# First weight and activation tiles fetched and split in halves, and the adapter's steps moved behind T3 in a Strassen LoRA layer

**Profiler page.** How to read it: one execution, slowest core, us unless ns; L and a number is a source line. 1 busy time by engine, 2 the same in 40 slices (tenths; PEclk the granted TensorE clock), 3 DMA queues, 4 the chain that set the end, 5 groups by cost and what they waited for, 6 DMA issues and landing times.

```text
span 179.6 us, 2290 instructions
## 1 busy us (share of the span) xinstructions
PE 174.7 (97%) x852; PEld 137.8 (77%) x852; DVE 117.4 (65%) x151; ACT 73.2 (41%) x99; POOL 24.8 (14%) x28
## 2 busy tenths in 40 slices
PE   7999999999999999999999999999999999999992
PEld 5786786667886887888888778768788888888881
DVE  4777999999999999922381257099990275620023
ACT  3318529406529499252422021750520735326000
POOL 1074348284020000000003200000000000000000
PEclk9999999999999999999999999999999999999999
DMA  6899992462003060998068200015000000604106
GB/s 173 292 395 386 390 387 87 172 209 91 0 0 117 0 231 8 277 331 317 9 232 248 108 0 0 4 47 187 2 0 0 4 0 0 235 0 175 62 0 234
DMA packets 12779, 24.28 MB, mean 135 GB/s; under 512 B 1760, under 2 KB 1760, under 8 KB 12768
## 3 DMA queue, kind: packets, MB, share of 16 engines
q1 hardware_dynamic: 11808, 20.98, 33.4%
q0 software_dynamic: 960, 3.15, 5.0%
HBM read 15.74 MB, written 8.39 MB: 134 GB/s over the span
## 4 chain that ended last, share of the span: by engine, by line
PE 66%; DVE 19%; issue 5%; DMA 3%; ACT 3%; POOL 2%; SPq 1%; DVEq 0%; ACTq 0%
PE g L723 12%; PE g L719 12%; PE g L727 12%; PE h L719 8%; PE h L727 8%; PE h L723 8%; DVE x_lo L506 4%; DVE hq L583 3%; DMA w_raw<-w 3%; DVE w_lo L495 2%; PE h L732 2%; DVE w_raw L513 1%; DVE x_sb L547 1%; DVE fa L598 1%; DVE w_raw L518 1%
## 5 line engine op out<-in xcount | busy, mean ns | idle before, releaser
L332 ACT ACTIVATE x_hi<-x_sb 128x1024 fp32r<-128x1024 f32 (+1 forms) x32 | 30.3, 950 | 49.1 <-PE h L719 12.1
L506 DVE TENSOR_TENSOR x_lo<-x_sb,x_hi 128x1024 fp32r<-128x1024 f32 (+1 forms) x20 | 20.8, 1044 | 17.6 <-ACT x_hi L332 17.3
L719 PE MATMUL g<-x_hi,w_hi 128*128 128x512 f32 x96 | 31.5, 396 | 0.1
L727 PE MATMUL g<-x_hi,w_lo 128*128 128x512 f32 x96 | 30.6, 390 | 0.0
L506 DVE TENSOR_TENSOR x_over<-x_sb,x_hi 128x1024 fp32r<-128x1024 f32 x12 | 14.7, 1223 | 12.9 <-ACT x_hi L332 12.9
L719 PEld LDWEIGHTS g<-x_hi,w_hi 128*128 128x128 f32 x96 | 17.8, 188 | 5.6 <-issue 1.0
L723 PE MATMUL h<-x_lo,w_hi 128*128 128x512 f32 x64 | 20.8, 391 | 0.3 <-DVE x_lo L506 0.3
L719 PE MATMUL h<-x_hi,w_hi 128*128 128x512 f32 x64 | 21.0, 394 | 0.0
L727 PEld LDWEIGHTS g<-x_hi,w_lo 128*128 128x128 f32 x96 | 18.0, 188 | 3.8
L723 PE MATMUL g<-x_lo,w_hi 128*128 128x512 f32 x64 | 20.9, 392 | 0.0
L727 PE MATMUL h<-x_hi,w_lo 128*128 128x512 f32 x64 | 20.7, 390 | 0.0
(11 more groups left out here) (67 smaller groups left out, 239.3 us busy)
## 6 DMA issues: line engine op xcount, KB each, us to landing
x_sb<-x SPq DMA_DIRECT2D x32, 256.0 KB, 5.2
out<-fa SPq DMA_DIRECT2D x24, 256.0 KB, 2.2
w_raw<-w SPq DMA_DIRECT2D x16, 256.0 KB, 6.9
out<-fb SPq DMA_DIRECT2D x8, 256.0 KB, 2.0
a_raw<-lora_a,a_at POOLq DMA_INDIRECT x8, 3.5
b_raw<-lora_b,b_at POOLq DMA_INDIRECT x4, 6.2
idx_sb<-idx SPq DMA_DIRECT2D x1, 4.0 KB, 4.8
bias_sb<-bias SPq DMA_DIRECT2D x1, 4.0 KB, 10.6
```

Of the source, the lines that this page charges most:

```text
L332: nc.scalar.activation(x_high(s, p, k), x_source(p, k), ACT.Copy).then_inc(x_hi_done[p], 1)
L506: nc.vector.tensor_tensor(x_low(s, p, k), x_source(p, k), x_high(s, p, k).bitcast(F32), ALU.subtract).then_inc(x_lo_done[p], 1)
L719: return nc.tensor.matmul(bank[j][:], w_high(p, k)[:, j * P:(j + 1) * P], x_high(s, p, k), start=start, stop=False, skip_group_check=p in ...
L727: return nc.tensor.matmul(bank[j][:], w_low(p, k)[:, j * P:(j + 1) * P], x_high(s, p, k), start=False, stop=(k == HALF - 1), skip_group_ch ...
```

**Old kernel.**

- profiled execution: 181.42 us, span 179.6 us
- granted TensorE clock: 9 in every slice (0.999 mean)
- PE busy: 174.7 us (97%), 852 matmuls
- DVE busy: 117.4 us (65%)
- ACT busy: 73.2 us (41%)
- chain that ended last: PE 66%, DVE 19%, issue 5%, DMA 3%, ACT 3%
- x tile, 256 KB: issue to landing: 5.2 us median
- w tile, 256 KB: issue to landing: 6.9 us median
- store of fb, 256 KB: issue to landing: 2.0 us median

**Reference program.**

```
base = einsum('bti,oi->bto', x, W) + b
A, Bm = lora_As[idx], lora_Bs[idx]
lora = einsum('btr,bro->bto', einsum('bti,bir->btr', x, A), Bm)
out = x + base + lora * 2
```

**Modification.** At the start the first weight tile comes as two halves of columns, one issued by ScalarE and one by SyncE; the high part of the first x tile is made half by ScalarE, half by VectorE, and TensorE begins with two of four banks' weights. At s = 0 one eviction of h is done earlier on ScalarE; the low part of T1's second pair goes ahead of the eviction `c11` on VectorE; the steps of the second chunk's adapter (`hs_high`, `hs_low`, `b_sign`, `split_b`) go behind the splits of T3 and S3, and its `low_rank` (in both super-steps) behind the product S3T3. At the end the last addition and the last store are done in two halves of tokens.

```diff
@@ sync
-                load_w(1, k, a12(k))
+                if k == 0:
+                    sp.dma_start(a12(0)[:, SECOND], w[0, HALF, :, SECOND]).then_inc(w_loaded[1][0], 16)
+                else:
+                    load_w(1, k, a12(k))
...
+            for tokens in (FIRST, SECOND):
+                sp.wait_ge(h_read, 12 * SUPERS + (1 if tokens == SECOND else 0))
+                first = (HALF - 1) * N + tokens.start
+                sp.dma_start(out[CHUNKS - 1, :, first:first + N // 2], fb[:, HALF - 1, tokens]
+                             ).then_inc(fb_stored[HALF - 1], 16)
@@ scalar
-            for k in range(HALF):
+            act.dma_start(a12(0)[:, FIRST], w[0, HALF, :, FIRST]).then_inc(w_first_loaded, 16)
+            act.wait_ge(x_loaded[B21][0], 16)
+            nc.scalar.activation(x_high(0, A12B21, 0)[:, FIRST], x_source(A12B21, 0)[:, FIRST], ACT.Copy
+                                 ).then_inc(x_hi_done[A12B21], 1)
+            for k in range(1, HALF):
                 act.wait_ge(x_loaded[B21][k], 16)
                 high_x(0, A12B21, k)
...
             high_w(S1T1, PAIRS[0])
+            fh(0, 0)
             act.wait_ge(t1_done, 1)
             high_x(0, S1T1, PAIRS[0])
             act.wait_ge(s1_done, 2)
             high_w(S1T1, PAIRS[1])
-            fh(0)
+            for j in range(1, HALF):
+                fh(0, j)
...
             high_w(S2T2, PAIRS[0])
-            hs_high(0, 1)
             act.wait_ge(t2_done, 2)
             high_x(0, S2T2, PAIRS[1])
             act.wait_ge(s2_done, 2)
             high_w(S2T2, PAIRS[1])
-            b_sign(0, 1)
+            hs_high(0, 1)
...
             high_w(S3T3, PAIRS[1])
+            b_sign(0, 1)
@@ vector
+                if k == 0:
+                    dve.wait_ge(w_first_loaded, 16)
+                    nc.vector.tensor_copy(w_high(A12B21, 0)[:, FIRST], a12(0)[:, FIRST]
+                                          ).then_inc(w_hi_done[A12B21], 1)
+                    dve.wait_ge(x_loaded[B21][0], 16)
+                    nc.vector.tensor_copy(x_high(0, A12B21, 0)[:, SECOND], x_source(A12B21, 0)[:, SECOND]
+                                          ).then_inc(x_first_done, 1)
+                    dve.wait_ge(w_loaded[1][0], 16)
+                    nc.vector.tensor_copy(w_high(A12B21, 0)[:, SECOND], a12(0)[:, SECOND]
+                                          ).then_inc(w_hi_done[A12B21], 1)
+                    dve.wait_ge(x_first_done, 1)
...
             low_w(S1T1, PAIRS[1])
+            low_x(0, S1T1, PAIRS[1])
             dve.wait_ge(bias_loaded, 16)
             c11(0)
-            low_x(0, S1T1, PAIRS[1])
             add_h(0, 1)
             for i in range(2):
                 make_t2(0, i)
                 make_s2(i)
-                if i == 1:
-                    hs_low(0, 1)
                 low_x(0, S2T2, PAIRS[i])
                 low_w(S2T2, PAIRS[i])
-            split_b(0, 1)
             for i in range(2):
                 make_t3(0, i)
                 make_s3(i)
                 low_x(0, S3T3, PAIRS[i])
                 low_w(S3T3, PAIRS[i])
+            hs_low(0, 1)
+            split_b(0, 1)
             make_t4(0, 0)
...
-            c12(SUPERS - 1)
+            for j in range(HALF - 1):
+                c12(SUPERS - 1, j)
+            for tokens in (FIRST, SECOND):
+                c12(SUPERS - 1, HALF - 1, tokens)
@@ tensor
                 product(s, S2T2, g, every, free=(g_read, 16 * s), done=g_done)
+                product(s, S3T3, g, every, free=(g_read, 16 * s + 4), done=g_done)
                 low_rank_ready(s, 1)
                 for j in every:
                     low_rank(1, 1, j, h, h_done)
-                product(s, S3T3, g, every, free=(g_read, 16 * s + 4), done=g_done)
```

More of the change, by code:

```diff
@@ L40 @@
 PAIRS = (slice(0, 2), slice(2, 4))
+ALL, FIRST, SECOND = slice(0, N), slice(0, N // 2), slice(N // 2, N)
 def lora_linear_kernel(nc, x, idx, w, bias, lora_a, lora_b, out):
@@ L92, in lora_linear_kernel @@
         w_loaded = [[sem(f"w_loaded{q}_{k}") for k in range(HALF)] for q in range(4)]
+        w_first_loaded = sem("w_first_loaded")
+        x_first_done = sem("x_first_done")
         bias_loaded = sem("bias_loaded")
@@ L186, in w_made, with w_hi_made @@
             return k + 1 if p < 2 else k // 2 + 1
+        def w_hi_made(p, k):
+            return w_made(p, k) + (1 if p == A12B21 else 0)
         def x_made(s, p, k):
@@ L260, in _ @@
                     store(2 * s, HALF + j, fa[:, j, :], fa_stored[j])
-                for j in range(HALF):
+                for j in range(HALF if s + 1 < SUPERS else HALF - 1):
                     sp.wait_ge(h_read, 12 * s + 8 + j + 1)
@@ L268, in _ @@
                         load_x(s + 1, B22, k)
+            for tokens in (FIRST, SECOND):
[3 more added lines that the diff above has]
+                             ).then_inc(fb_stored[HALF - 1], 16)
             for j in range(HALF):
                 sp.wait_ge(fa_stored[j], SUPERS * 3 * 16)
-                sp.wait_ge(fb_stored[j], SUPERS * 16)
+                sp.wait_ge(fb_stored[j], SUPERS * 16 + (16 if j == HALF - 1 else 0))
         @block.gpsimd
@@ L366, in biased, with fh @@
                                      ).then_inc(g_read, 1)
[L368 to L373, removed]
+            def fh(s, j):
+                act.wait_ge(h_done, 12 * s + j + 1)
+                if s >= 1:
+                    act.wait_ge(fa_stored[j], s * 3 * 16)
+                nc.scalar.activation(fa[:, j, :], h[j][:], ACT.Copy).then_inc(h_read, 1)
             def f2(s):
@@ L460, in _ @@
                 hs_high(s, 0)
-                fh(s)
+                for j in range(HALF):
+                    fh(s, j)
                 for i in range(2):
@@ L490, in low_w @@
                 last = k.stop - 1 if isinstance(k, slice) else k
-                dve.wait_ge(w_hi_done[p], w_made(p, last))
+                dve.wait_ge(w_hi_done[p], w_hi_made(p, last))
                 if p == A22T4:
@@ L605, in c22, with c12 @@
                     nc.vector.tensor_tensor(fa[:, j, :], h[j][:], fa[:, j, :], ALU.add).then_inc(h_read, 1)
[L607 to L611, removed]
+            def c12(s, j, tokens=ALL):
+                dve.wait_ge(h_done, 12 * s + 8 + j + 1)
+                dve.wait_ge(g_read, 16 * s + 4 + j + 1)
+                nc.vector.tensor_tensor(fb[:, j, tokens], h[j][:, tokens], fb[:, j, tokens], ALU.add
+                                        ).then_inc(h_read, 1)
             dve.wait_ge(off_diag_made, 1)
@@ L627, in _ @@
             for k in range(HALF):
-                dve.wait_ge(w_loaded[1][k], 16)
-                nc.vector.tensor_copy(w_high(A12B21, k), a12(k)).then_inc(w_hi_done[A12B21], 1)
+                if k == 0:
[9 more added lines that the diff above has]
+                    dve.wait_ge(x_first_done, 1)
+                else:
+                    dve.wait_ge(w_loaded[1][k], 16)
+                    nc.vector.tensor_copy(w_high(A12B21, k), a12(k)).then_inc(w_hi_done[A12B21], 1)
                 low_x(0, A12B21, k)
@@ L684, in _ @@
                     low_x(s, A12B21, k)
-                c12(s - 1)
+                for j in range(HALF):
+                    c12(s - 1, j)
                 split_b(s, 0)
@@ L745, in product @@
                     pe.wait_ge(x_hi_done[p], x_made(s, p, k))
-                    if s == 0:
-                        pe.wait_ge(w_hi_done[p], w_made(p, k))
-                    if k == HALF - 1:
+                    first_tile = s == 0 and p == 0 and k == 0
+                    if first_tile:
+                        pe.wait_ge(x_first_done, 1)
+                        pe.wait_ge(w_hi_done[p], 1)
+                    elif s == 0:
+                        pe.wait_ge(w_hi_done[p], w_hi_made(p, k))
+                    if first_tile:
+                        groups = [js]
+                    elif k == HALF - 1:
                         groups = [(j,) for j in js]
@@ L757, in product @@
                                 pe.wait_ge(free[0], free[1] + j + 1)
+                            if first_tile and j == HALF // 2:
+                                pe.wait_ge(w_hi_done[p], w_hi_made(p, k))
                             first = high(s, p, k, j, bank, start=(k == 0 and p not in ONTO))
```

**Predicted.** TensorE sets the end, paced by VectorE until about 68 us; with most removed waits given back, the chain's shift and the tail save 0.1 to 0.6 us, giving 180.4 us, range 179.6 to 181.0 us.

**Effect.** The edit hardly moved the run time (+0.44%).

The changed kernel takes 181.49 us (median of 7; 181.29 to 181.63), the kernel before 180.6 us in the same series (180.27 to 181.11): a ratio of 1.0044, 95% interval 1.0028 to 1.006. It is slower by about 0.8 us by that ratio (0.9 us between the medians), and outside the range that was forecast.

What follows compares the result with a forecast made beforehand.

Steps and rivals of the forecast that it cites:

- the waits taken from TensorE are given back at A22T4: TensorE: removing 1.6 us or a little more of waits gains little, nearly all returning while A22T4 waits for S3T3's evictions.
- VectorE's steps up to T4 are only reordered: VectorE before T4: the adapter's two steps still stand ahead, so T4's first half ends near 62.7 us as before.
- One eviction of h, put ahead of a high part of T1 on ScalarE: ScalarE: the earlier eviction of h was to cost VectorE's chain 0.1 to 0.2 us.
- the slower case: 181.4 us if halved first loads delay the second weight tile and late adapter steps on ScalarE stall VectorE; chance 0.09.
- the gains set against it: Start and end: VectorE's chain starting 0 to 0.5 us earlier, and a tail 0.2 us shorter less one more issue.
- The second weight tile: Start of VectorE's chain: 128 KB fewer ahead in SyncE's queue may bring this tile 0 to 0.5 us earlier.
- The last addition and store in halves: Tail: the 0.69 us addition in halves and a smaller last store give 0.2 us less one more issue.
- The sum of 0.1 to 0.6 us: Whole kernel: net time saved by the shift of VectorE's chain and the tail, giving about 180.4 us.

**Why the prediction was wrong.**

**The main cause.** The end of this kernel is set by the moment at which VectorE starts T4 in the first super-step, and the new order makes that moment later in the usual execution. Behind T4, ScalarE makes four high parts and then evicts S3T3's banks, which TensorE needs to enter A22T4. In eight traces (before twice, the change, and five parts of it) the third weight load of A22T4 came 6.93 to 6.94 us after T4's start and the last addition 107.9 to 108.1 us after that, although T4 itself started anywhere between 60.80 and 61.78 us. With T4 put ahead of the adapter's two steps in the changed kernel, and nothing else touched, T4 started 2.17 us earlier, TensorE's waits of 0.64, 0.33 and 0.39 us at A22T4 were gone, and the time was 179.95 us: 0.41% below the kernel before, where the change itself is 0.44% above it. In those eight traces the span ended 118.1 to 118.2 us after T4's start. The median span of the timed executions is 179.0 us for the kernel before (35 of them) and 179.7 us for the changed one (7), which puts T4 near 60.9 us before and near 61.6 us after the change, an estimate.

**Right: the waits taken from TensorE are given back at A22T4.** The forecast said that the waits at T1's low part (0.74 us) and at the entry of S3T3 would go and be paid back where A22T4 waits for the evictions. So it was: they went, and A22T4's waits grew from one of 0.20 us to the three above. A part was given back earlier, where S2T2 begins: 0.58 us of waiting there, 0.21 us before.

**Wrong: "VectorE's steps up to T4 are only reordered, so T4's first half ends near 62.7 us as before".** This is the step that failed. The work is the same, but an order has waits of its own, and on an engine that is busy without a break each of them moves T4. Two kinds were found.
- The adapter's two steps (`hs_low`, `split_b`), put behind the splits of T3 and S3: from the start of T2 to that of T4, the same work in either order, VectorE took 20.71 us in all four traces with the old place and 20.89 to 20.93 us in the four with the new place right ahead of T4. In the old place `hs_low` filled time in which VectorE would have waited for ScalarE's high part: it cost 0.87 us there and costs 1.00 us ahead of T4. The rest, up to 0.07 us, is at the high part of T3's second half, which ScalarE begins that much later after its evictions of S2T2. This half alone made the kernel 0.26% slower (0.10 to 0.42%).
- One eviction of h, put ahead of a high part of T1 on ScalarE: it takes about half a microsecond of ScalarE, and where TensorE's low_rank is late it waits for that too (0.53 us in the trace with the reordering alone, no idle time in the trace of the change). ScalarE's high part came 0.08 to 0.73 us after the sum T1 that it needs was finished in five traces with the move, and 0.03 to 0.04 us after it in all four without. VectorE's low part behind it started 1.32 to 1.95 us after the start of the sum S1's second half in four of the five, 1.27 to 1.28 us in the four without; in the fifth VectorE itself was late at that sum, by 0.46 us of waiting for GpSimd. This half (with T1's low part moved) alone cost 0.24% (0.11 to 0.37%). The traces do not show that loss by themselves: from that sum to T2 VectorE took 12.61 to 13.37 us with this half and 12.54 to 13.05 us without.

The prediction had put 0.1 to 0.2 us on the second and named waits of VectorE before T4 only in its sentence on the slower case, with a chance of 0.09. How the 0.8 us divide between the two halves is not settled: each alone costs about 0.4 us, the two together with the old start 0.25 to 0.33%, and one trace per kernel cannot hold the average, since the timed executions of the kernel before lie up to 1.4 us apart.

**Wrong: the gains set against it.** The second weight tile, at which VectorE's chain starts, was to come 0 to 0.5 us earlier with 128 KB fewer ahead of it in SyncE's queue; VectorE began on it at 7.24 us, before at 7.19 us. SyncE issued it at 2.12 us, before at 2.11 us, so the halved tile in front freed no time in the issuing. With the first tile halved and nothing else changed, the time stayed where it was (0.9991, 0.9972 to 1.001). The last addition and store in halves were to bring 0.2 us; from the start of the last addition to the end it was 3.2 us in either form, since the second half's issue ends 1.28 us after that start, where the whole store's ended at 1.05 us, and the shorter way to landing (1.8 instead of 2.0 us) only makes up for it. The sum of 0.1 to 0.6 us has a lower end of 0.0 us by its own terms (0, less 0.2, plus 0.2), which changes nothing here.

**The trace before was no median.** The forecast compared with a trace whose T4 stood at 61.44 us. That execution took 181.42 us, where the kernel's median is 180.8 us. In a trace of 180.70 us, taken with the first tile halved and nothing else changed, T4 stood at 60.80 us. In the late trace GpSimd's subtraction for the adapter had fallen on VectorE's low part of T1 (1.68 instead of 1.22 us). In the new order that low part comes first and takes 1.23 us, so that against the late trace the new order looks 0.2 us worse, and against the median 0.8 us.

**What to carry to other kernels.**

When one engine is busy without a break up to the step that releases the next stage, look for that step and ask what stands ahead of it in the engine's list: work that is not needed for it goes behind it. Here two lines moved were worth 1.5 us by the times (1.1 us in the two traces), while work moved from one place ahead of it to another was worth less than nothing. Before moving a step out of a place, look whether it filled a wait there. Before moving an eviction up in a list, look at what it waits for and how long it takes: it brings both to everything behind it. Compare a trace with the spread of the timed runs before reading differences of a few tenths from it.

**What the hardware showed that was not expected.**

GpSimd's subtraction of two SBUF operands (1.30 us) slowed VectorE's subtraction of two SBUF operands from 1.22 us to between 1.60 and 1.72 us where it had begun first, and left VectorE's four evictions, which read one operand from PSUM, at 2.73 us. The Trainium skill, "GPSIMD Engine Reference", section "Specifications", says that the two engines share their SBUF interfaces and contend when VectorE has two SBUF inputs; both measurements agree with it. In the new order it was the other way round: in four traces VectorE's subtraction had begun first and kept its 1.23 us, and GpSimd's took 1.46 to 1.57 us. In all seven traces with such an overlap the later of the two was longer by the overlap (0.31 to 0.64 us) less 0.14 to 0.16 us.

In the changed kernel's trace the first four weight loads took 1.40 us, where four took 0.87 us in the next tile, and the second tile began at 8.53 us, before at 7.94 us. The first four matmuls, of 512 columns, stand about 0.43 us apart, those behind them 0.23 us, while the profile's granted clock reads 1.00 for the stretch, the higher of TensorE's two levels (2.4 GHz); what slowed them stays open. Ahead of it TensorE had run its warm-up matmuls without a break from 1.06 us on. It is not a trait of the change: with the same start the four loads took 0.76 us in the trace with T4 first and 1.01 us with the start alone changed, and with the old start the first three loads took 0.53 to 0.93 us. With the reordering alone it shows what that can do: the second tile began at 8.73 us, TensorE's low_rank came at 27.14 us, before at 26.34 us, and the eviction put ahead on ScalarE waited for it.
